# A DLRM tower: one-hot ids as 16-bit words on every partition, table parts as halves of words, pairs within two blocks side by side

**Profile.** The page is one execution under the profiler, slowest core; times in us unless marked ns, Lnnn a source line. Parts: engine busy times, 40 slices in busy tenths (PEclk is TensorE's granted clock), DMA queues, the critical chain, the costliest instruction groups (busy, mean ns, idle before and its releaser), DMA issues.

```text
span 195.8 us, 3359 instructions
## 1 busy us (share of the span) xinstructions
PE 169.5 (87%) x1428; PEld 51.2 (26%) x1428; DVE 140.4 (72%) x128; ACT 38.2 (19%) x56; POOL 125.1 (64%) x129
## 2 busy tenths in 40 slices
PE   2489989979959399949898999987999899999994
PEld 0024433211222122211223222332223222223441
DVE  0499997798959167936798779957999569981500
ACT  2793631100011201121111021121111220001312
POOL 4787878777777777777777777777899970000000
PEclk9999999999999879996999999999999999999999
DMA  5999910001100010000110100000100000000000
GB/s 132 374 381 395 368 24 13 17 13 15 15 16 12 13 13 17 13 13 13 17 14 13 17 13 12 15 14 13 17 0 0 5 0 0 0 3 0 0 0 2
DMA packets 6248, 9.86 MB, mean 50 GB/s; under 512 B 2877, under 2 KB 4865, under 8 KB 6105
## 3 DMA queue, kind: packets, MB, share of 16 engines
q1 hardware_dynamic: 2464, 7.83, 10.9%
q0 software_dynamic: 3456, 1.78, 5.6%
q10 hardware_dynamic: 312, 0.04, 0.2%
HBM read 9.63 MB, written 0.00 MB: 49 GB/s over the span
## 4 chain that ended last, share of the span: by engine, by line
POOL 39%; PE 38%; issue 14%; DVE 3%; DMA 2%; ACT 1%
POOL e_nat L301 39%; PE t_ps L594 14%; PE z_ps L496 12%; PE spare L569 4%; PE t_ps L600 4%; PE t_ps L623 4%; DVE prod L466 3%; DMA e_nat<-in_tbl,ids_sb 1%; DMA ids_sb<-in_ids 1%; PE spare L556 1%; ACT part L389 1%; ACT prod L409 0%; PE z_ps L631 0%; ACT y L412 0%
## 5 line engine op out<-in xcount | busy, mean ns | idle before, releaser
L466 DVE TENSOR_TENSOR prod<-t_ps,e_blk 128x1024 f32<-128x1024 f32 (+1 forms) x91 | 112.0, 1273 | 32.3 <-PE t_ps L594 28.9
L301 POOL DMA_INDIRECT e_nat<-in_tbl,ids_sb x108 | 104.5, 968 | 34.5 <-issue 32.6
L594 PE MATMUL t_ps<-e_blk,w_sb 32*128 32x512 f32 (+1 forms) x382 | 63.9, 658 | 7.4 <-DVE prod L466 6.2
L496 PE MATMUL z_ps<-prod,select 128*32 128x512 f32 x382 | 52.4, 620 | 0.0
L594 PEld LDWEIGHTS t_ps<-e_blk,w_sb 32*128 32x128 f32 (+1 forms) x382 | 17.3, 186 | 39.7 <-DVE prod L466 32.8
L389 ACT COPY part<-spare 128x512 f32<-128x512 f32 x16 | 9.4, 585 | 67.1 <-PE spare L569 67.1
L316 POOL TENSOR_TENSOR h<-h,part 128x512 f32<-128x512 f32 x16 | 19.9, 1285 | 0.4 <-ACT part L389 0.3
L569 PE MATMUL spare<-z,w 128*32 128x256 f32 x256 | 19.1, 379 | 0.0
L433 DVE TENSOR_SCALAR onehot<-hot_ids,row_of 128x2048 bf16<-128x2048 f16 x26 | 18.0, 754 | 0.5 <-ACT hot_ids L362 0.5
L496 PEld LDWEIGHTS z_ps<-prod,select 128*32 128x32 f32 x382 | 7.7, 109 | 37.8 <-DVE prod L466 25.1
L535 PE MATMUL z_ps<-onehot,table_parts 128*32 128x512 bf16 x216 | 13.7, 416 | 0.0
(11 more groups left out here) (26 smaller groups left out, 42.3 us busy)
## 6 DMA issues: line engine op xcount, KB each, us to landing
e_nat<-in_tbl,ids_sb POOLq DMA_INDIRECT x108, 2.4
w<-in_w_z SPq DMA_DIRECT2D x1, 1536.0 KB
w_sb<-in_w SPq DMA_DIRECT2D x2, 640.0 KB, 11.1
table<-in_hot_table SPq DMA_DIRECT2D x2, 512.0 KB, 4.8
w_sb<-in_w SPq DMA_DIRECT2D x1, 960.0 KB, 9.2
w_sb<-in_w SPq DMA_DIRECT2D x1, 704.0 KB, 7.2
table<-in_hot_table SPq DMA_DIRECT2D x1, 640.0 KB, 7.0
w_sb<-in_w SPq DMA_DIRECT2D x1, 576.0 KB
```

The source lines that it names most:

```text
L301: pool.indirect_dma_start(out=e_nat[:, n - HOT, bt, f % Q, :], out_offset=None, in_=tables[ORDER[f]], in_offset=bass.IndirectOffsetOnAxis( ...
L466: nc.vector.tensor_tensor(prod[:, PROD_AT[k]:PROD_AT[k] + n, :], t_ps[:, T_AT[k]:T_AT[k] + n, :], by, ALU.mult).then_inc(prod_ready, 1)
L496: last = nc.tensor.matmul(z_ps[D * g:D * (g + 1), :], select[:, D - Q - at:2 * D - Q - at], prod[:, PROD_AT[k] + t - FIRST_TILE[k], :], st ...
L594: last = nc.tensor.matmul(t_ps[:, T_AT[k] + at, :], w[row:row + rows, slot(n, m), :], e_blk[row:row + rows, n, :], start=True, stop=True)
```

**Old kernel.**

| what | value |
|---|---|
| time, median of 3 runs | 199.66 us (198.0 to 199.71) |
| profiled execution: its time, its span | 197.6 us, 195.8 us |
| busy, share of the span | TensorE 87%, VectorE 72%, GpSimd 64%, ScalarE 19% |
| chain that ended last, by engine | GpSimd 39%, TensorE 38%, issue 14%, VectorE 3% |
| first one-hot, first slice matmul, first pair matmul | 8.95 us, 12.71 us, 34.20 us |
| gathers: first, last, mean of one | 3.18 us, 139.39 us, 968 ns |
| DMA in the slices up to 24 us | 368 to 395 GB/s |

**Reference program.**

```python
e = jnp.stack([tbl_0[ids[:, 0]], ..., tbl_38[ids[:, 38]]], axis=1)      # 512 x 39 x 32
p, q = e[:, ROW, :], e[:, COL, :]                                       # all 741 pairs i < j
z = jnp.einsum('bpc,apc,bpa->bp', p, L0_rec_w, q)                       # one 32x32 matrix per pair
h = jnp.concatenate([z, dense_ctx], axis=1)                             # 512 x (741 + 16)
h = jnp.maximum(h @ W_top1 + b_top1, 0.0)                               # 512
h = jnp.maximum(h @ W_top2 + b_top2, 0.0)                               # 256
y = h @ W_top3
```

**Patch.** The ids of the one-hot blocks are stored as the low 16-bit words and loaded by three DMAs that repeat them on all 128 partitions; the matmuls, casts and buffers of the old broadcast go. A table's first part is now the upper half of each float32 word, read in place as bfloat16 with a step of two; VectorE subtracts it into `rest`, whose upper half is the second part, and writes the third part into `rest`'s lower halves. ScalarE's casts go. The pairs within a block no longer make a group of their own: two blocks share one group of four tiles behind the crosses of the odd block, each tile made of four 32x32 matmuls. There are 50 groups where there were 55, with the same 191 tiles. Block transposes stand two groups ahead of the last cross group's end for all blocks. One-hots have 6 buffers where they had 7.

```diff
-OHBUF = 7
+OHBUF = 6
+SPLIT_BY_POOL = ()
+WITHIN = [({0: None, 1: 0, 2: 0, 3: 1}, {0: 3, 1: 2, 2: 3, 3: None}),
+          ({0: 1, 1: 3, 2: 1, 3: 0}, {0: 2, 1: None, 2: None, 3: 2})]
+def within(n):
+    tiles = []
+    for met in WITHIN[n % 2]:
+        met = {q: (r if r is not None and max(q, r) < size(n) else None) for q, r in met.items()}
+        tiles.append((n, n, None, D, met))
+    return tiles
+def cell(n, tile, q):
+    r = WITHIN[n % 2][tile][q]
+    return q if r is None else r
 def plan():
     for n in range(NBLK):
-        if size(n) == Q:
-            for m in range(n):
+        for m in range(n):
+            if size(n) == Q:
                 groups.append([[full(n, m, 0), full(n, m, 1)], [full(n, m, 2), full(n, m, 3)]])
-            low, high = {1: 0, 2: 0, 3: 1}, {0: 3, 1: 2, 2: 3}
-            groups.append([[(n, n, 0, 2 * D, low), (n, n, 2 * D, 2 * D, high)]])
...
+        if n % 2:
+            groups.append([within(n - 1), within(n)])
 def last_group(n):
-    return max(g for g in range(NG) if GROUPS[g][0][0][0] == n)
+    return max(g for g in range(NG) if GROUPS[g][0][0][0] == n and GROUPS[g][0][0][1] != n)
 def transpose_at(n):
-    if n == HOT:
-        return 0
     return last_group(n - 1) + 1 - AHEAD[n]
-AHEAD = {n: (0 if n < 5 else 2) for n in range(NBLK)}
+AHEAD = {n: 2 for n in range(NBLK)}
 def steps():
-    out = [("ids",), ("table high", 0), ("broadcast", 0), ...
+    out = [("onehot", 0), ("onehot", 1), ("split", 0)]
+    made = 2
     for s in range(NSLICE):
         while made < min(NSLICE, s + OHBUF - 1):
+            if made in FIRST_SLICE:
+                out.append(("split", FIRST_SLICE.index(made)))
             out.append(("onehot", made))
...
+        def halves(tile):
+            two = tile[:].bitcast(bf16).rearrange("p q j (d s) -> p q j d s", s=2)
+            return two[:, :, :, :, 0], two[:, :, :, :, 1]
+        parts_of = [(halves(table[h])[1], halves(rest[h])[1], halves(rest[h])[0]) for h in range(HOT)]
+        def split(engine, queue, h):
+            queue.wait_ge(table_in[h], 16)
+            engine.tensor_tensor(rest[h][:], table[h][:], parts_of[h][0], ALU.subtract).then_inc(table_rest[h], 1)
+            queue.wait_ge(table_rest[h], 1)
+            engine.tensor_tensor(parts_of[h][2], rest[h][:], parts_of[h][1], ALU.subtract).then_inc(table_low[h], 1)
...
-            act.dma_start(hot_raw[:], hot_ids).then_inc(hot_in, 16)
             act.dma_start(row_of[:], hot_rows).then_inc(row_of_in, 16)
+            for h in range(HOT):
+                every = bass.AP(hot_ids.tensor, hot_ids.offset + h * Q * B, [[0, P], [1, Q * B]])
+                act.dma_start(hot_ids_16[:, h * Q * B:(h + 1) * Q * B], every).then_inc(hot_in[h], 16)
...
-                            last = nc.tensor.matmul(hot_ps[h][D * q:D * (q + 1), :], table_parts[h][:, i, q, j, :],
+                            last = nc.tensor.matmul(hot_ps[h][D * q:D * (q + 1), :], parts_of[h][i][:, q, j, :],
                                                     onehot[:, s % OHBUF, q * B:(q + 1) * B],
                                                     start=(j == 0 and i == 0), stop=(j == JS[h] - 1 and i == 2))
...
-                            last = nc.tensor.matmul(t_ps[:, T_AT[k] + at, :], w[row:row + rows, slot(n, m), :],
-                                                    e_blk[row:row + rows, n, :], start=True, stop=True)
+                            if m < n:
+                                last = nc.tensor.matmul(t_ps[:, T_AT[k] + at, :], w[row:row + rows, slot(n, m), :],
+                                                        e_blk[row:row + rows, n, :], start=True, stop=True)
+                            else:
+                                for q in range(Q):
+                                    r = cell(n, at, q)
+                                    last = nc.tensor.matmul(t_ps[D * q:D * q + D, T_AT[k] + at, :],
+                                                            w[D * r:D * r + D, slot(n, m), D * q:D * q + D],
+                                                            e_blk[D * r:D * r + D, n, :], start=True, stop=True)
```

More of the change, by code:

```diff
@@ L53, in plan @@
     for n in range(NBLK):
-        if size(n) == Q:
-            for m in range(n):
+        for m in range(n):
+            if size(n) == Q:
                 groups.append([[full(n, m, 0), full(n, m, 1)], [full(n, m, 2), full(n, m, 3)]])
-            low, high = {1: 0, 2: 0, 3: 1}, {0: 3, 1: 2, 2: 3}
-            groups.append([[(n, n, 0, 2 * D, low), (n, n, 2 * D, 2 * D, high)]])
-        else:
-            for m in range(n):
+            else:
                 groups.append([[full(n, m, r) for r in range(size(n))]])
-            low, high = {1: 0, 2: 0}, {1: 2}
-            groups.append([[(n, n, 0, 2 * D, low), (n, n, 2 * D, 2 * D, high)]])
+        if n % 2:
+            groups.append([within(n - 1), within(n)])
     return groups
@@ L150, in steps @@
         out.append(("slice", s))
-        out += early.get(s, [])
         if s == DENSE_AT:
@@ L180, with tower @@
 NORMAL_BLOCKS = NBLK - HOT
-def tower(nc, dense_t, ids_t, tables, hot_ids, hot_tables, hot_rows, which_c, w_all, w1_z, w1_dense, b1_t, w2_t, b2_t,
+def tower(nc, dense_t, ids_t, tables, hot_ids, hot_tables, hot_rows, w_all, w1_z, w1_dense, b1_t, w2_t, b2_t,
           w3_t, ident_c, select_c, out):
@@ L186, in tower @@
     bf16 = mybir.dt.bfloat16
-    fp16 = mybir.dt.float16
+    int16 = mybir.dt.int16
     int32 = mybir.dt.int32
@@ L215, in tower @@
         select = sb("select", [P, 2 * D - Q])
-        hot_raw = sb("hot_raw", [Q * HOT, B], int32)
-        hot_16 = sb("hot_16", [Q * HOT, B], fp16)
-        which = sb("which", [Q * HOT, Q * HOT, P], fp16)
         row_of = sb("row_of", [P, NSLICE])
@@ L223, in early_sb @@
                 return early.enter_context(nc.sbuf_tensor(name, shape, dt))
-            hot_ids_16 = early_sb("hot_ids_16", [P, Q * HOT * B], fp16)
+            hot_ids_16 = early_sb("hot_ids_16", [P, Q * HOT * B], int16)
             table = [early_sb(f"table{h}", [P, Q, JS[h], D]) for h in range(HOT)]
-            table_parts = [early_sb(f"table_parts{h}", [P, 3, Q, JS[h], D], bf16) for h in range(HOT)]
+            rest = [early_sb(f"rest{h}", [P, Q, JS[h], D]) for h in range(HOT)]
             onehot = early_sb("onehot", [P, OHBUF, Q * B], bf16)
@@ L241, in tower @@
         y_ps = z_ps[:, 0:P]
-        hot_ps = [z_ps[:], spare[:], z_ps[:]]
+        hot_ps = [z_ps[:], spare[:], z_ps[:], spare[:]]
+        def halves(tile):
+            two = tile[:].bitcast(bf16).rearrange("p q j (d s) -> p q j d s", s=2)
+            return two[:, :, :, :, 0], two[:, :, :, :, 1]
+        parts_of = [(halves(table[h])[1], halves(rest[h])[1], halves(rest[h])[0]) for h in range(HOT)]
         dense_ps = [t_ps[:, m, :] for m in range(H1 // P)]
         ids_in = sem("ids_in")
-        hot_in = sem("hot_in")
+        hot_in = [sem(f"hot_in{h}") for h in range(HOT)]
         row_of_in = sem("row_of_in")
@@ L254, in tower @@
         pad_zeroed = sem("pad_zeroed")
[L255 to L261, removed]
+        table_rest = [sem(f"table_rest{h}") for h in range(HOT)]
+        table_low = [sem(f"table_low{h}") for h in range(HOT)]
         onehot_ready = sem("onehot_ready")
@@ L295, in _ @@
             nc.gpsimd.memset(e_blk[P - D:P, NBLK - 1, :], 0.0).then_inc(pad_zeroed, 1)
+            for h in SPLIT_BY_POOL:
+                if h == SPLIT_BY_POOL[0]:
+                    pool.wait_ge(pad_zeroed, 1)
+                split(nc.gpsimd, pool, h)
+                pool.wait_ge(table_low[h], 1)
             pool.wait_ge(ids_in, 16)
@@ L324, in _ @@
             sp.dma_start(ids[:], ids_t).then_inc(ids_in, 16)
-            sp.dma_start(which[:], which_c).then_inc(hot_in, 16)
             for h in range(HOT):
@@ L357, in _ @@
             for step in STEPS:
[L358 to L374, removed]
+                if step[0] == "picked":
                     h = step[1]
@@ L417, in _ @@
             for step in STEPS:
[L418 to L424, removed]
+                if step[0] == "onehot":
                     s = step[1]
                     h, j = SLICES[s]
+                    if s == 0:
+                        dve.wait_ge(row_of_in, 16)
                     if j == 0:
-                        dve.wait_ge(ids_ready, Q // 2 * (h + 1))
+                        dve.wait_ge(hot_in[h], 16)
                     if s >= OHBUF:
@@ L434, in _ @@
                                             row_of[:, s:s + 1], None, ALU.is_equal).then_inc(onehot_ready, 1)
[L435 to L446, removed]
+                elif step[0] == "split" and step[1] not in SPLIT_BY_POOL:
+                    split(nc.vector, dve, step[1])
                 elif step[0] == "group":
@@ L503, in spare_free @@
                 if USE[step] == 0:
-                    pe.wait_ge(e_hot, min(HOT, 2))
+                    pe.wait_ge(e_hot, HOT)
                 else:
@@ L511, in _ @@
             for step in STEPS:
```

(15 more changed lines are left out.)

**Estimate beforehand.** GpSimd's gathers, one every 1.25 us, and TensorE were taken to bound the kernel behind the start. 2.1 us more work against a 1.9 us earlier start, with some 0.5 us of waiting saved, gave 199.2 us, range 196.6 to 202.0.

**Effect.** The kernel now needs 0.96% more time.

The changed kernel takes 201.19 us, median of 14 executions (199.26 to 207.35), and the kernel before 198.2 us over 14 (198.0 to 199.71). The ratio is 1.0096, 95% interval 1.0064 to 1.0129: about 1% slower. The eight others took 199.26 to 201.22 us, so this one stands at their upper end, and its 3.3 us are more than the 1% of the ratio.

The account below looks back on a forecast made before the run.

Parts of the forecast that it names:

- 2.1 us more work behind block 8's transposes: From block 8's transposes on, one full and two double groups (7.5 us) replace three single ones (5.4 us by estimate).
- 1.9 us for their earlier start: Block 8's transposes can start at 126.8 us, when its gathers land, instead of 128.68 us.
- 0.5 us of a wait saved: Some 0.5 us is saved where the old order had TensorE wait 0.80 us for ScalarE.
- the front, the one-hot lookups ahead of the pair work, gets shorter: At the start, first one-hot some 3 us sooner; pair work may begin 1 to 3 us before 34.2 us.
- the waits for gathers would take up what changes ahead of them: Block 7's 0.80 us gather wait takes the front's 1 to 3 us, since the gathers don't move.
- block 8's gathers would set the time: Block 8's last gather lands at about 126.8 us; TensorE idles about 1.5 us before it.
- the 32 small matmuls of a double group might issue slower: In double groups, 32 small matmuls issue slower than eight large ones; with a lower clock, 202.5 us.
- a longer wait would lower TensorE's clock: About 1.5 us idle before block 8 lowers TensorE's clock; with slower small matmuls, 202.5 us.

**Why the prediction was wrong.**

The forecast was 199.2 us, a hair below the 199.66 us that three executions of the kernel before had given; over fourteen it takes 198.2 us. The measured time was 201.19 us, 1.0% slower by the ratio. The range of 196.6 to 202.0 us held it. The forecast added up 2.1 us more work behind block 8's transposes, 1.9 us for their earlier start and 0.5 us of a wait saved; in the traces of the two kernels the same three terms are 4.1 us more, 0.7 us earlier and nothing saved, which makes the 3.3 us by which the span grew.

- **That the front, the one-hot lookups ahead of the pair work, gets shorter: it did not.** I had pair work begin 1 to 3 us sooner than at 34.20 us. The first one-hot came at 7.88 us where it came at 8.95 us, 1.1 us sooner and not 3, and the first pair matmul at 34.14 us. In that first stretch TensorE was busy 22.10 us in place of 26.38 us, but VectorE 25.34 us in place of 25.56 us: its one-hots and subtractions fill the time.
- **That the waits for gathers would take up what changes ahead of them: right, but with no saving to take, and at blocks 5 and 6 and not 7.** With the new front alone, on the old order of the pair work, the kernel took 0.9992 of its old time (0.9943 to 1.0041), although TensorE was busy 165.0 us and no longer 169.5 us. Its pair work began 0.84 us later than before, and the wait for block 5's gathers shrank from 2.98 to 1.33 us. GpSimd issues a gather every 1.25 us as before.
- **That block 8's gathers would set the time: the wrong wait.** I had TensorE reach block 8's transposes ahead of their gathers and go on at 126.8 us. In the trace after, the last of these gathers was issued at 124.40 us, as forecast, but the last wait for a gather is block 6's (3.98 us, up to 86.96 us); TensorE came to blocks 7 and 8 after their gathers and waited 0.80 us for ScalarE at each. Block 8's transposes stood at 127.95 us, 0.7 us sooner than before and not 1.9, and the 0.80 us of which I had saved some 0.5 was still there.
- **That the work behind block 8 would grow by 2.1 us: it grew by 4.1 us, the step that failed by most.** From block 8's transposes to the last part of the first dense layer (layer 1) it was 179.46 - 127.95 = 51.5 us, against 176.13 - 128.68 = 47.45 us. I priced the old single groups (the pairs within one block) and the new double ones (those of two blocks) by TensorE's pace alone, the single ones at an estimate of 1.8 us that no row gave, and took a product's 1.27 us as an unchanged price, without counting how many products now stand there. They are 33 where they were 30, 42.60 us of VectorE against 39.25 us. TensorE's own work grew by 2.9 us (47.75 against 44.89 us), and its idle time by 1.2 us. The timeline after shows four waits of TensorE for VectorE in that stretch, one of 0.32 us and these of 1.02, 1.20 and 0.41 us, where the old kernel had 1.31 and 0.32 us:

```profile
158.46 1.13 PE L587 MATMUL t_ps<-e_blk,w_sb 32*128 32x512 f32 x6 [1.02 <-DVE prod L468]
...
176.89 1.15 PE L592 MATMUL t_ps<-e_blk,w_sb 32*32 32x512 f32 x32 [1.20 <-DVE prod L468]
...
179.46 1.96 PE L599 MATMUL t_ps<-z,w 128*128 128x512 f32 x4 [0.41 <-DVE prod L468]
```

- **The main cause** is the new order of the pair work behind the last wait for a gather. The inner pairs of an even block now wait for the odd block, and a block's transposes are counted from the last cross group (pairs of two blocks) and no longer from the single group behind it. So the transposes stand one full group, two products, earlier in TensorE's fixed order, and block 4's inner pairs, one product more, have moved behind block 6's. Behind the last wait, block 6's, 61 products stand where 58 did (75.56 us of VectorE against 72.33 us), and the stretch to the last layer-1 part takes 92.50 us against 89.30 us: 3.2 of the 3.3 us by which the span grew. With the new groups and their order alone, on the old front, the kernel took 1.0118 of its old time (1.0079 to 1.0157), and this stretch, with the same 61 products, 91.62 us: 2.3 us more than before at the same granted clock of 0.88 from 86 to 100 us. With the changed kernel's transposes put one group later and nothing else touched, it took 0.9963 (0.9896 to 1.0031), and the stretch 89.48 us with 59 products.
- **That the 32 small matmuls of a double group might issue slower: they don't.** They took 1.15 to 1.16 us, the eight of a full group 1.14 us.
- **That a longer wait would lower TensorE's clock: the clock was lower, and it is the likely rest of the loss.** The granted clock of the changed kernel was 0.76 of full speed from 86 to 100 us, against 0.88 in the same window before. Behind its 3.98 us wait for block 6 the transposes, the first full group's matmuls and its sums took 1.11, 2.09 and 1.94 us (0.66, 1.86 and 1.94 us before, behind 2.82 us); at the full clock the last two take 1.14 and 1.07 us, so they ran near the lower of the two levels, 1.2 GHz. The length of the wait alone does not tell the loss: with the new order alone TensorE waited 4.93 us there, yet the window's clock was 0.88 and the stretch 0.9 us shorter than in the changed kernel. That these 0.9 us are the clock's rests on one trace of each. I had put this at block 8; it came at blocks 5 and 6. With the front alone the stretch from block 6 to the end was 1.1 us longer than before (110.1 against 109.0 us), about what 0.94 us of earlier gathers had gained.

**What to carry to other kernels.**

Where one engine runs a fixed order and waits for a slow stream in it, what is saved or lost ahead of the wait can be worth nothing, as with the new front alone, where pair work began 0.84 us later and the wait for block 5 took it; and TensorE's 4.5 us of saved work were worth nothing where VectorE set the length. Find the last wait that still binds after the change, and count what stands behind it on every engine that is nearly full there, in instructions and not in groups. Moving a wait earlier in the order, or putting work off behind it, can cost most of that work's time: three products and their matmuls cost 2.3 to 3.2 us here. Merging small groups into large ones may also take away short steps in which the other engine catches up; no run here tests that by itself, but with double groups TensorE waited 2.6 us for VectorE behind the last transposes, and not at all before.

**What the runs showed of the hardware that was not expected.**

In two traces with the new front one gather took 8.01 us, where the longest before took 1.76 us. GpSimd and VectorE in the profile of the changed kernel at 207.17 us:

```profile
26.02 8.01 POOL L332 DMA_INDIRECT e_nat<-in_tbl,ids_sb  x1 [0.30 <-issue]
26.44 6.77 DVE L445 TENSOR_SCALAR onehot<-hot_ids,row_of 128x2048 bf16<-128x2048 int16 x10
```

and in the kernel with transposes one group later, at 204.32 us:

```profile
26.15 8.01 POOL L332 DMA_INDIRECT e_nat<-in_tbl,ids_sb  x1 [0.30 <-issue]
...
26.61 6.74 DVE L445 TENSOR_SCALAR onehot<-hot_ids,row_of 128x2048 bf16<-128x2048 int16 x10
```

In both the gather ends 0.8 us after the last one-hot (33.21 and 34.03 us; 33.35 and 34.16 us), and every later gather lands some 6 us later. The Trainium skill (SBUF — State Buffer, "Who interferes with whom") says that GpSimd and a VectorE instruction in a two-port mode lock each other out of a shared pair of ports for a whole instruction. The two ends would fit that; but other gathers beside the same row took 1.02 to 1.37 us, and with a small subtraction put behind each of the row's one-hots two of six executions still took 204 us or more. The long executions came only with the new front: 14 of the 40 of kernels that have it took 203 us or more (one of four with the front alone), none of four with the old front and the new groups, and none of the kernel before. Only two of the 14 were traced, so that the others come of the same gather is not shown. What makes one gather in some executions wait for the whole row stays open: with GpSimd's zeroing of the pad put behind its wait for the ids the gather that meets the row still began 0.40 us ahead of it, and two of six executions took 207.4 us.
